# Graph network layers on one core: the per-feature running sums of the two source stages become one scan per unit

### What is the reference?

```
edge_index = jnp.stack([src, dst])          # 50000 edges, sorted by dst; 100000 nodes, 64 features
h = jnp.maximum(_layernorm(x), 0.0)
x = x + _L0_gnn_ref(h, edge_weight, edge_index, 2)     # two hops of a weighted segment sum
h = jnp.maximum(_layernorm(x), 0.0)
x = x + _L1_gnn_ref(h, edge_index, W, b)    # h @ W, scaled by degrees, segment_sum over dst
h = jnp.maximum(_layernorm(x), 0.0)
x = x + _L2_gnn_ref(...)                    # segment_sum(x[src], dst), then an MLP of 64-64-64
h = jnp.maximum(_layernorm(x), 0.0)
x = x + _L3_gnn_ref(...)                    # edge MLP 160-128-64, segment_sum, node MLP 128-128-64
```

### Which lines change?

The rows of `h`, of `us`, of `sq` and of `hin` get 64 x 15 elements in place of 14 x 64, and `h` is kept by feature: 15 slots for each feature, slot 0 for the sum handed over from the unit before, slots 1 to 14 for the 14 edges. One `tensor_tensor_scan` of 960 elements per unit replaces the 14 instructions. Its factor, `same` with a 0 in slot 0, is spread over the 64 features by ScalarE (`source_factor`, 960 elements a unit) into the buffer of `us`. The scan writes into the buffer of `sq`, which the squares of the layer norm also use. A VectorE copy of 64 elements hands the last sum to slot 0 of the other unit, and ScalarE copies the 14 sums of each feature back into `acc`, laid out by edge (`source_sums`). `ms1` and `hs2` in DRAM take the wider rows; readers and writers of `h` and `hin` on VectorE go with a stride of 15 elements. The diff, cut to its core:

```diff
+SLOTS = G + 1
+EXT = D * SLOTS
...
-        ms1, hs2 = dram("ms1", [P, T * D]), dram("hs2", [P, T * D])
+        ms1, hs2 = dram("ms1", [P, U * EXT]), dram("hs2", [P, U * EXT])
...
+        tmp_cnt = sb("tmp_cnt", [P, 2 * T])
+        tmp, cnt = tmp_cnt[:, 0:T], tmp_cnt[:, T:2 * T]
+        same_slots = tmp_cnt[:, 0:U * SLOTS]
...
-        xin, hin, xw, h, vt, ga = (pair(n, unit) for n in ("xin", "hin", "xw", "h", "vt", "ga"))
+        xin, xw, vt, ga = (pair(n, unit) for n in ("xin", "xw", "vt", "ga"))
+        hin_x, h_x, us_x, sq_x = (pair(n, [P, EXT]) for n in ("hin", "h", "us", "sq"))
+        hin, h, us, sq = ([t[:, 0:W].rearrange("p (g d) -> p g d", d=D) for t in ts] for ts in (hin_x, h_x, us_x, sq_x))
...
+        def slots(t):
+
+            return t[:, :].rearrange("p (d s) -> p d s", s=SLOTS)
+
+        def by_column(t):
+            return slots(t)[:, :, 1:SLOTS].rearrange("p d g -> p g d")
...
+                sp.dma_start(hin_x[b][:, :], ms1[:, bass.ds((2 * i + b) * EXT, EXT)]).then_inc(sp_[1].load[b], 16)
...
+                t, s, rest = (ga, xs1, ms1) if k == 0 else (xw, xs2, hs2)
+                sp.dma_start(s[:, at], flat(t[b])).then_inc(f.kept[b], 16)
+                sp.dma_start(rest[:, bass.ds((2 * i + b) * EXT, EXT)], h_x[b][:, :]).then_inc(f.kept[b], 16)
...
+            def source_factor(k, i, b, first):
+
+                f = sp_[k]
+                if k == 1:
+                    act.wait_ge(*f.turned.at(i, ("v", b)))
+                elif not first:
+                    act.wait_ge(*f.variance.at(i - 1, ("run", b)))
+                act.sem_inc(s_passed, 1)
+                row = same_slots[:, bass.ds((2 * i + b) * SLOTS, SLOTS)].unsqueeze(1).broadcast_to([P, D, SLOTS])
+                f.deviation.raise_by(nc.scalar.copy(slots(us_x[b]), row), ("factor", b))
+
+            def source_squares(k, i, b, first):
+                f, before = (sp_[0], STEPS - 1) if first else (sp_[k], i - 1)
+                if not (first and k == 0):
+                    act.wait_ge(*f.acc_ready.at(before, ("a", b)))
+                    act.wait_ge(*f.variance.at(before, ("carry", b)))
+                ln_squares(sp_[k], i, [b], "l")
+
+            def source_sums(k, i, b, first):
+                f = sp_[k]
+                act.wait_ge(*f.variance.at(i, ("run", b)))
+                if not first:
+                    act.wait_ge(f.stored[b], 16 * i)
+                elif k == 1:
+                    act.wait_ge(sp_[0].stored[b], 16 * STEPS)
+                f.acc_ready.raise_by(nc.scalar.copy(full(acc[b]), by_column(sq_x[b])), ("a", b))
...
                 dense_square(j, "l1", 0)
                 if k is not None:
-                    ln_squares(sp_[k], i, [0], "l")
+                    source_factor(k, i, 0, first)
+                    source_factor(k, i, 1, first)
+                    source_squares(k, i, 0, first)
...
-                    ln_squares(sp_[k], i, [1], "l")
+                    source_squares(k, i, 1, first)
...
                 dense_relu(l, "odd", 0)
+                if k is not None:
+                    source_sums(k, i, 0, first)
                 dense_square(j, "l2", 1)
...
                 dense_relu(j, "h2", 1)
+                if k is not None:
+                    source_sums(k, i, 1, first)
...
+            column = same_slots.rearrange("p (u s) -> p u s", s=SLOTS)
+            link(V.memset(column[:, :, 0:1], 0.0))
+            link(V.tensor_copy(column[:, :, 1:SLOTS], same[:, :].rearrange("p (u g) -> p u g", g=G)))
+            link(V.memset(slots(h_x[0])[:, :, 0:1], 0.0))
...
+            def source_sum(own, i, b, first):
                 f = sp_[1]
                 own.wait((f.got[b], 16 * G * (i + 1)), (f.load[b], 32 * (i + 1)))
-                f.ga_free.raise_by(V.tensor_tensor(full(us[b]), full(hin[b]), full(ga[b]), ALU.add), ("g", b))
+                own.wait(sp_[0].variance.at(STEPS - 1, ("run", b)) if first else f.variance.at(i - 1, ("run", b)))
+                f.ga_free.raise_by(V.tensor_tensor(full(us[b]), by_column(hin_x[b]), full(ga[b]), ALU.add), ("g", b))
...
             def source_normal(own, k, i, b, first):
                 f = sp_[k]
                 own.wait(marks[k, b])
+                if b == 1:
+                    own.wait(f.variance.at(i, ("carry", 0)))
+                elif not first:
+                    own.wait(f.variance.at(i - 1, ("carry", 1)))
                 if not first:
-                    dve.wait_ge(*f.acc_ready.at(i - 1, ("a", b)))
                     dve.wait_ge(f.kept[b], 16 * 2 * i)
-                f.state_ready.raise_by(V.scalar_tensor_tensor(full(h[b]), full(xc[b]), 0.0, stat(b, 3), ALU.max, ALU.mult),
-                                       ("x", b))
+                f.state_ready.raise_by(V.scalar_tensor_tensor(by_column(h_x[b]), full(xc[b]), 0.0, stat(b, 3), ALU.max,
+                                                              ALU.mult), ("x", b))
 
             def source_run(own, k, i, b, first):
+
                 f = sp_[k]
-                ready = [f.state_ready.at(i, ("x", b))]
+                own.wait(f.state_ready.at(i, ("x", b)), f.variance.at(i, ("l", b)))
+                dve.wait_ge(*f.deviation.at(i, ("factor", b)))
+                f.variance.raise_by(V.tensor_tensor_scan(sq_x[b][:, :], us_x[b][:, :], h_x[b][:, :], 0.0, ALU.mult, ALU.add),
+                                    ("run", b))
+                own.wait(f.variance.at(i, ("run", b)))
                 if b == 1:
-                    ready.append(f.acc_ready.at(i, ("a", 0)))
+                    dve.wait_ge(f.kept[0], 16 * 2 * (i + 1))
                 elif not first:
-                    ready.append(f.acc_ready.at(i - 1, ("a", 1)))
-                if not first:
-                    dve.wait_ge(f.stored[b], 16 * i)
-                prev = None if first and b == 0 else acc[1 - b][:, G - 1, :]
-                running(own, i, b, lambda g: acc[b][:, g, :], prev, 0, lambda g: h[b][:, g, :], same, ecol(i, b),
-                        ready, range(G), final=lambda ins: f.acc_ready.raise_by(ins, ("a", b)))
+                    dve.wait_ge(f.kept[1], 16 * 2 * i)
+                f.variance.raise_by(V.tensor_copy(slots(h_x[1 - b])[:, :, 0:1], slots(sq_x[b])[:, :, G:SLOTS]), ("carry", b))
```

More of the change, by code:

```diff
@@ L213, in gnn @@
         flag = sb("flag", [P, T])
-        tmp = sb("tmp", [P, T])
-        cnt = sb("cnt", [P, T])
+        tmp_cnt = sb("tmp_cnt", [P, 2 * T])
+        tmp, cnt = tmp_cnt[:, 0:T], tmp_cnt[:, T:2 * T]
+        same_slots = tmp_cnt[:, 0:U * SLOTS]
         map_idx = sb("map_idx", [P, T], I32)
@@ L238, in gnn @@
         acc = pair("acc", unit)
-        us = pair("us", unit)
         wide_all = sb("wide", [P, 8, G, D])
@@ L255, in gnn @@
         spare = sb("spare", [P, T])
-        xc, sq = pair("xc", unit), pair("sq", unit)
+        xc = pair("xc", unit)
         st = [sb(f"st{q}", [P, 4, G]) for q in range(6)]
@@ L483, in gnn @@
             f.kept = [sem(f"s{k}_state_stored{b}") for b in B2K]
+            f.variance = Signal(f.variance.sem, [("l", 0), ("l", 1), ("run", 0), ("carry", 0), ("run", 1), ("carry", 1)])
+            f.deviation = Signal(f.deviation.sem, [("factor", 0), ("factor", 1), ("l", 0), ("l", 1)])
             sp_.append(f)
@@ L676, in source_load @@
             def source_load(i, b):
-                for t, s in ((xin, xs1), (hin, ms1)):
-                    sp.dma_start(flat(t[b]), s[:, bass.ds(ecol(i, b) * D, W)]).then_inc(sp_[1].load[b], 16)
+                sp.dma_start(flat(xin[b]), xs1[:, bass.ds(ecol(i, b) * D, W)]).then_inc(sp_[1].load[b], 16)
+                sp.dma_start(hin_x[b][:, :], ms1[:, bass.ds((2 * i + b) * EXT, EXT)]).then_inc(sp_[1].load[b], 16)
             def source_state(k, i, b):
@@ L682, in source_state @@
                 after.wait_ge(*f.state_ready.at(i, ("x", b)))
-                state, rest = ((ga, xs1), (h, ms1)) if k == 0 else ((xw, xs2), (h, hs2))
-                for t, s in (state, rest):
-                    sp.dma_start(s[:, at], flat(t[b])).then_inc(f.kept[b], 16)
+                t, s, rest = (ga, xs1, ms1) if k == 0 else (xw, xs2, hs2)
+                sp.dma_start(s[:, at], flat(t[b])).then_inc(f.kept[b], 16)
+                sp.dma_start(rest[:, bass.ds((2 * i + b) * EXT, EXT)], h_x[b][:, :]).then_inc(f.kept[b], 16)
             def source_sums(k, i, b):
@@ L721, in t_load @@
                 at = bass.ds(tcol(i, b) * D, W)
-                for t, s in ((xin, xs2), (hin, hs2), (a3, rows(tables[0])), (a4, rows(tables[1]))):
+                for t, s in ((xin, xs2), (a3, rows(tables[0])), (a4, rows(tables[1]))):
                     sp.dma_start(flat(t[b]), s[:, at]).then_inc(tt.load[b], 16)
+                sp.dma_start(hin_x[b][:, :], hs2[:, bass.ds(tunit(i, b) * EXT, EXT)]).then_inc(tt.load[b], 16)
                 if not (isinstance(i, int) and i == 0):
@@ L1493, in one_pass @@
                 dense_relu(j, "h2", 1)
+                if k is not None:
```

(18 more changed lines are left out.)

### What did one profiled run look like?

How to read it: one execution, slowest core, us unless ns; L and a number is a source line. 1 busy time by engine, 2 the same in 40 slices (tenths; PEclk the granted TensorE clock), 3 DMA queues, 4 the chain that set the end, 5 groups by cost and what they waited for, 6 DMA issues and landing times. The chain is left out here.

```text
span 5301.6 us, 67935 instructions
## 1 busy us (share of the span) xinstructions
PE 3629.5 (68%) x18146; PEld 2907.3 (55%) x18258; DVE 3414.4 (64%) x7361; ACT 1784.6 (34%) x3984; POOL 3405.5 (64%) x2949
## 2 busy tenths in 40 slices
PE   3766666666289999766666667676527777777874
PEld 2544444444189999644444455555426666665663
DVE  5444334443165555488888869999757777777672
ACT  2533444334111111133333333433214444344341
POOL 2877777777578888755545345655654666666654
PEclk9766666666555555588888888988868888888886
DMA  4233332332344444323323223333432312223220
GB/s 142 43 53 53 53 53 42 53 53 38 78 74 69 69 69 70 39 89 107 101 95 111 80 97 119 132 136 119 138 112 66 101 63 89 82 70 102 65 63 19
DMA packets 323086, 424.92 MB, mean 80 GB/s; under 512 B 206679, under 2 KB 224573, under 8 KB 322428
## 3 DMA queue, kind: packets, MB, share of 16 engines
q1 hardware_dynamic: 146956, 335.86, 18.0%
q0 software_dynamic: 176000, 87.72, 13.6%
HBM read 245.54 MB, written 212.59 MB: 86 GB/s over the span
## 5 line engine op out<-in xcount | busy, mean ns | idle before, releaser
L851 POOL DMA_INDIRECT ga<-table,isl x784 | 829.8, 1058 | 271.7 <-issue 231.4
L888 POOL DMA_INDIRECT hop<-acc,osl x392 | 636.4, 1624 | 198.5 <-issue 127.1
L924 POOL DMA_INDIRECT xu<-acc,osl x392 | 618.4, 1578 | 141.9 <-issue 99.7
L1104 PE MATMUL tp<-us,wide 128*128 128x64 f32 x1568 | 341.1, 422 | 352.9 <-DVE us L1735 352.9
L1104 PEld LDWEIGHTS tp<-us,wide 128*128 128x128 f32 x1568 | 336.6, 333 | 359.3 <-issue 359.3
L987 POOL DMA_INDIRECT out_x<-acc,osl x392 | 422.5, 1078 | 133.9 <-issue 111.7
L851 POOL DMA_INDIRECT ga<-xu,isl x392 | 413.4, 1054 | 139.0 <-issue 117.2
L1156 PE MATMUL tp<-us,wide 128*128 128x64 f32 x1568 | 416.8, 422 | 119.3 <-DVE wide L1894 119.2
L851 POOL DMA_INDIRECT ga<-in_x,isl x392 | 391.5, 999 | 119.8 <-issue 97.2
L1119 PE MATMUL tp<-xw,cc 128*128 128x394 f32 x784 | 401.5, 608 | 94.7 <-ACT found L1387 94.3
L1156 PEld LDWEIGHTS tp<-us,wide 128*128 128x128 f32 x1568 | 380.4, 333 | 124.0 <-issue 97.4
(11 more groups left out here) (324 smaller groups left out, 8845.7 us busy)
## 6 DMA issues: line engine op xcount, KB each, us to landing
wide<-xu SPq DMA_DIRECT2D x84, 448.0 KB, 3.6
zx<-key_rows SPq DMA_DIRECT2D x28, 896.0 KB, 4.5
out_x<-wide SPq DMA_DIRECT2D x56, 448.0 KB, 2.7
table<-acc SPq DMA_DIRECT2D x56, 448.0 KB, 2.4
xin<-xs SPq DMA_DIRECT2D x56, 448.0 KB, 3.8
wide<-table SPq DMA_DIRECT2D x56, 448.0 KB
xu<-in_x SPq DMA_DIRECT2D x25, 1000.0 KB, 5.7
hop<-zeros SPq DMA_DIRECT2D x1, 12544.0 KB, 35.6
```

Of the source, the lines that this page charges most:

```text
L851: nc.gpsimd.indirect_dma_start(o[:, g, :], None, table, bass.IndirectOffsetOnAxis(idx[:, g:g + 1], 0)).then_inc(s, 16)
L888: nc.gpsimd.indirect_dma_start(hop, bass.IndirectOffsetOnAxis(osl[b][:, g:g + 1], 0), acc[b][:, g, :], None, bounds_check=hop_max, oob_is_ ...
L924: nc.gpsimd.indirect_dma_start(xu, bass.IndirectOffsetOnAxis(osl[b][:, g:g + 1], 0), acc[b][:, g, :], None, bounds_check=all_max, oob_is_e ...
L1104: t = nc.tensor.matmul(o[:, g * D:g * D + D], equal[b][:, c, (g % 2) * P:(g % 2) * P + P], us[b][:, c, :], start=n == 0, stop=n == 1)
```

### What were the times without the change?

| quantity | value |
|---|---|
| measured time, median | 5305.4 us |
| the profiled execution's own time | 5303.36 us |
| its span | 5301.6 us |
| busy over the span: PE, DVE, ACT, POOL | 3629.5, 3414.4, 1784.6, 3405.5 us |
| 2400 to 2600 us (stage 0): PE, DVE, ACT, POOL busy | 124.20, 175.15, 75.40, 116.58 us |
| same stretch: granted TensorE clock | 0.86 |
| running-sum instructions of the source stages (`acc<-acc,same,h`) | 782, 284 ns each at the median |
| ACT square of a unit (`sq<-xc`, 128x896) | 938 ns at the median |
| `ms<-h`, `xs<-ga` stores, issue to landing | 3.1 and 2.5 us |
| one gather (`ga<-in_x,isl`), issue to landing | 2.5 us |

### What happened to the run time?

The kernel now needs 0.81% more time.

The time went from 5305.35 us to 5347.31 us (medians of eight runs each), a ratio of 1.0081 with a 95% interval of 1.007 to 1.0092. The profiled execution took 5351.06 us, with a span of 5349.3 us. It was slower, where 85 us of gain had been forecast.

The account below looks back on a forecast made before the run. The prediction took VectorE to bound both source stages, with stage 0's gather cycle close behind. Gains of 50 us in stage 1, 28 us in stage 0 and 7 us at the ends made 85 us: 5220 us, range 5175 to 5262.

Parts of the forecast that it names:

- the sum: Whole kernel: the forecast's added gains in both source stages and at their ends, 85 us, giving 5220 us.
- VectorE sets the pace of the source stages: Both source stages: VectorE is the busiest engine, in stage 1 busy for 186.61 of 200 us.
- the scan costs 2.2 us and the handover 0.4 us: Source stages, per unit: scan at twice an ordinary instruction, 2.2 us, plus 0.4 us for handover copy and wait.
- 3.2 us of VectorE time gained per unit: Source stages: running sum of 5.84 us replaced by scan and handover, 3.2 us gained per unit, 6.5 us per pass.
- The way to a slower kernel that the forecast named: Stride-15 accesses on VectorE and ScalarE at half pace or delaying squares: over 6 us a pass, about 5330 us; slower 0.04.
- The second cycle of stage 0: Stage 0: gathers, landing, VectorE's part and store take 52.5 us against a 54.3 us pass, limiting gain to some 2 us.
- 28 us of gain: Stage 0: some 2 us gained a pass over 14 passes, then waiting on gathers.
- The new waits for PE: Source stages: without the sums that covered them, about 2 us of new waits for PE's products per pass.
- ScalarE's additions: Source stages: about 4 us of new ScalarE work per pass, fitting into its idle time.
- 50 us: Stage 1: 4.5 us gained on each of 11 passes with dense work.
- the 7 us from the ends of the stages: Ends of both source stages: perhaps 7 us of gain.

### Why was the prediction wrong?

The main cause: the running sum was made short by a layout that puts a stride of 15 elements into instructions around it. A VectorE instruction over 896 elements takes 1.69 us with that stride on one operand and 1.08 us without. With the strides taken out and the scan kept (the order of the elements is left out) the kernel ran in 5284.9 us, against 5347.3 us with them and 5305.4 us before the change: 62.4 us of cost, where the sum had set nothing. A second cost that the sum had at nothing is that the scan, with both inputs in SBUF, holds up GpSimd's gathers: 20 to 23 us, measured by moving one input to PSUM in stage 0 alone.

- **That VectorE sets the pace of the source stages** was right for stage 1: 186.6 of 200 us busy before. In stage 0 it was busy for 175 of 200 us, and the gathers' cycle was close behind, as the forecast said.
- **That the scan costs 2.2 us and the handover 0.4 us** was right: 2.15 us, and 2.4 us for both. By the Trainium skill (DVE: opcode table, instruction layouts, handler registers and perf-mode slots, Datapath and trigger behaviour) the built-in scan runs at half throughput; the trace agrees, with 2.15 us for 960 elements against 1.08 us for 896.
- **The sum left the strided accesses at the price of contiguous ones.** This is the step that failed: it counted 3.2 us of VectorE time gained per unit and nothing for the longer write of `h` and the longer reads of `hin`. The measured price is 0.6 us per instruction: 1.2 us in a stage 0 pass, 2.4 us in a stage 1 pass. The Trainium skill (SBUF — State Buffer, Specifications (TRN2)) states that SBUF has lines of 16 bytes and that each cross to a new line pays a penalty, with at least two hits per line needed for full bandwidth. The trace agrees in kind: the elements here lie 60 bytes apart and both a strided write and a strided read take 0.6 us longer.
- **The way to a slower kernel that the forecast named** was the right one, at a chance of 0.04: strided accesses on VectorE and ScalarE at half pace, over 6 us a pass, about 5330 us. That its time lies near the measured 5347.3 us is in part luck. Over 6 us on each of 28 passes is more than 168 us, which would have made about 5390 us out of the forecast's 5220 us; the measured price is 1.2 and 2.4 us a pass, ScalarE's stride cost nothing in the run that tested it, and the final stage (21 us) and the gathers that the scan holds up (20 us), which it did not name, are part of the measured time.
- **The final stage was left out of the sum.** It has no running sum of the changed kind, but it reads the stored `h`, now by feature, 28 times on its path. It grew from 1414.8 to 1435.7 us; with that read alone made contiguous it was 1419.3 us and the kernel took 5330.8 us.
- **The second cycle of stage 0 was the right mechanism with terms that did not stay the same.** The cycle is: 28 gathers, their landing, VectorE up to the write of `h`, the store. The forecast added 39.4 + 2.5 + 6.6 + 4.0 = 52.5 us and so had 28 us of gain. With the change the gathers take 42.9 us at the median and VectorE's part 7.3 us. The landing was 1.5 us, not 2.5: the 2.5 us run from the start of a gather, and the sum added them to the end of the last one. A VectorE instruction with both inputs in SBUF holds up a gather that begins inside it until 0.7 to 0.9 us after its end. Of the 14 short instructions each lasted 0.28 us with gaps between, and a gather that began inside one took 0.94 us (median of 55); the scan lasts 2.15 us in one piece, and the strided write of `h` 1.70 us. With the factor of the scan in PSUM in stage 0, the scan as long as ever, and no strides, the gathers took 39.9 us and the kernel 5261.7 us; with both inputs in SBUF, 41.9 us and 5284.9 us. Stage 0 then gained 25.5 us on the old kernel. That this is near the 28 us forecast is in part luck: the landing was 1 us shorter than in the sum, but some passes still had gathers of 41 to 43 us or waited for PE. That it is the kind of inputs and not the length was shown by a reduction of 2.15 us with one input (the running sum is left out): 5258.9 us. By the Trainium skill (SBUF — State Buffer, SBUF: two separate sides) VectorE and GpSimd share a pair of SBUF ports that is locked for a whole instruction, and a VectorE operation with two SBUF inputs takes it against a GpSimd operation that reads SBUF; these three runs agree, for gathers that take their indices from the tile `isl`.
- **The granted TensorE clock in stage 0 was not in the sum.** It went from 0.87 before to 0.82 with the change and to 0.82 with the strides taken out, and with the factor in PSUM it was 0.86. These are means of times at 2.4 GHz (1.0) and at 1.2 GHz (0.5). The lines, for the old kernel, without strides, and without strides with the factor in PSUM in stage 0 (length, busy and count of PE, PEld, DVE, ACT, POOL, clock, DMA share, GB/s):

```profile
2330.00:3000.00 670.00, 429.53 (x2326) 322.35 (x2352) 583.03 (x936) 256.06 (x347) 359.79 (x360) 0.87 0.31 101
```

```profile
2330.00:3000.00 670.00, 462.45 (x2333) 350.93 (x2334) 546.71 (x638) 297.20 (x394) 384.04 (x360) 0.82 0.31 102
```

```profile
2330.00:3000.00 670.00, 454.27 (x2399) 343.06 (x2425) 566.54 (x659) 304.32 (x401) 365.32 (x361) 0.86 0.33 107
```

  Without strides TensorE sat idle from 2523.6 to 2529.3 us, waiting for VectorE, and was at 1.2 GHz from 2526.9 to 2540.5 us. So part of the 23.2 us that the factor in PSUM gives back may come through the clock. The gathers do bind: without strides, in 7 of 12 steps of stage 0 VectorE's reduction waited for a gather to land. How much is each share stays open. In stage 1, from 3200 to 3480 us, the clock was 0.89 in the old kernel, 0.90 with the change and 0.91 without strides, so it does not explain the loss there.
- **The new waits for PE were sized too small.** The forecast had 2 us a pass. In the trace without strides VectorE waits 3.6 us a pass for PE at the addition behind each running sum, where the old kernel shows no such wait. Waits of VectorE between 3200 and 3760 us, some ten passes of stage 1 (total us, times, longest), before and without strides:

```profile
DVE st L1946 <- ACT st L1434: 6.9, 8, 1.4
```

```profile
DVE wide L2021 <- PE mm L1060: 36.3, 20, 2.6
DVE st L2002 <- ACT st L1448: 8.0, 10, 1.6
```

  So even without strides the stage 1 pass fell by 2.5 us (57.5 to 54.9 us, from the write of `h` to the one nine passes on) and not by 4.5 us. One of these nine passes took 60.1 us, at a granted clock of 0.81; the others took 53.6 to 54.6 us. With the strides it fell by 0.9 us only (to 56.6 us): 6.6 us of sums saved, less 3.4 us of waits for PE and 2.4 us of strides. The stage as a whole even grew by 7.2 us, since its last steps, which have no dense work, wait for gathers: VectorE sat idle for 18.3 us before the last step's read, against 10.5 us in the old kernel.
- **ScalarE's additions** were harmless, as forecast, though larger: it was busy for 139 us more, 5.0 us a pass, where about 4 us had been set. With its copy of the sums at a stride and nothing else strided the kernel took 5278.5 us, not more than without that stride.

The books, for the kernel with no stride and the scan's factor in PSUM in stage 0: it gains 43.6 us (5305.35 to 5261.71 us), 41 us less than the 85 us forecast. By stages, in the profiled executions, which differ by 42.6 us: stage 0 gave 25.5 of 28 us; stage 1 gave 19.1 of 50 us, because its passes fell by 2.5 us and not by 4.5 us (22 us over eleven passes) and its last steps waited some 8 us longer for gathers; the 7 us from the ends of the stages did not show; and the part after stage 1 took 2.1 us more. The scan's two SBUF inputs in stage 0 take 23.2 us back, the strides 62.4 us more. Of the kernels with the scan that keep the order of the elements none beat the old one: 5327.1 us with the factor in PSUM in stage 0, 5347.3 us without.

### What carries over to other kernels?

When a layout is changed to make one instruction cheap, price every reader and writer of that tile again, in the later stages too, and by their stride. Here each sum fell from 5.8 to 2.4 us, but waits for PE and held gathers left only 20 us of that as time, and 0.6 us on each of 112 VectorE instructions outweighed it. Where GpSimd issues gathers and their cycle is close behind the pass, one long VectorE instruction with two SBUF inputs was worse here than many short ones; with one of the inputs in PSUM it held up no gather. And an engine that gets faster in a schedule of fixed order gains only up to the next product it waits for, so look at when that product is ready before you count the gain.

### What did the runs show of the hardware that was not expected?

- A stride of 60 bytes between 4-byte elements makes a VectorE instruction over 896 elements 0.6 us longer (1.08 to 1.69 us), the same for a write (`h<-xc,st`) and for a read of one of two inputs (`us<-hin,ga`). On ScalarE a copy went from 0.93 to 1.75 us.
- A gather that begins inside a VectorE instruction with two SBUF inputs ends 0.7 to 0.9 us after that instruction (311 of 312 such gathers of stage 0 in the old kernel, with the change and without strides), so it takes up to 2.6 us in place of 0.94 us. It showed in the old kernel too: there one that began at 2540.06 us, inside `wide<-cc,st` (2539.85 to 2540.93 us), took 1.69 us, while the 41 that began inside additions with one input in PSUM (`wide<-wide,mm`) took 0.94 to 0.95 us. A copy of 14 indices on GpSimd that took 0.19 us elsewhere took 2.14 us at the start of a scan (2565.88 us).
- The scan takes the same 2.15 us whether its factor comes from SBUF or from PSUM.
